# Graph attention in 16 batches: per-head packs for batch 0, and a rearranged last batch

## The chip, the cores and the metric

The kernel runs on one core of one Trainium2 chip. The metric is the device time of that core, in microseconds (us), from start to end of one execution. All times below are of the kernel before the change.

## The reference

The input is x, 16 batches of 512 nodes with 256 features, and an adjacency matrix adj of 512 x 512 for each batch. With 8 heads of 32 features the output is, for each batch:

```python
q, k, v = heads(x @ Wq), heads(x @ Wk), heads(x @ Wv)
scores = jnp.where(mask, q @ k.T / sqrt(32), -inf)       # per head, 512 x 512
attn = softmax(scores)
out = relu(concat_heads(attn @ v)) @ Wo
result = layernorm(x + out)                                # over the 256 features
```

## The kernel before

**Tiles.** A batch has G = 2 groups of HG = 4 heads, and NT = 4 tiles t of 128 nodes. A score tile is one head and one t, 128 x 512; there are 32 a batch, numbered n in the order g, t, head (`place`, L71). Each score tile is computed twice. First S (`scores`, L486, the matmul on L492) goes with queries on partitions into one of two banks ps_s, and VectorE takes each row's masked maximum (`maximum`, L746, L755; "M" below). Then S transposed (`scores_transposed`, L495, L511; "ST" below) goes into one of three banks ps_st with the mask and the maximum already in it, and ScalarE takes the exponential (L660) into probs_t, which has four slots of four heads. Before an ST tile its bank gets the mask, as a copy by ScalarE (L672), as a copy by VectorE in the last batch (L791), or as a matmul behind ST (L515) for the seven tile numbers in `UNSEEDED`. In the text "S12" is the S matmul of tile 12, "M12" its maximum.

**Precision by packs.** q and k are each split into a high part (copied by ScalarE, `copy_hi`, L681) and a low part (subtracted by VectorE, `copy_lo`, L773). `lay_out` (L403) on the SP queue moves them by six DMAs of 256 KB a group into q_pack and k_pack, where 96 partitions hold high, low and high parts interleaved; a 97th row of q_pack gets the maxima (`lay_out_max`, L416, four small DMAs). S of a group waits for all six DMAs, the first ST of a group for the maxima too.

**Behind the scores.** TensorE multiplies the probabilities by v, four heads side by side ("pv", L527), POOL adds probs_t over the four t (`sum_probs`, L887, L898), and TensorE sums those over partitions with a matrix of ones ("den", L546). VectorE turns, inverts and spreads the denominators (L799, L804, L811), POOL multiplies attn_t by them (L911), TensorE projects with w_o ("out", L602), VectorE adds x (L826) and takes statistics (L831), POOL takes the power -0.5 (L904), and ScalarE writes the rows.

**Order.** Everything is ordered by hand. Each engine runs periods -3 to 16. In period b at position pos (-1 to 31) TensorE issues ST of the tile 8 positions on (of batch b, or for the last 8 positions of batch b + 1) and S of tile pos of batch b + 1; the tables (`EXTRA`, `SCALAR_EXTRA`, `VECTOR_EXTRA`, `GPSIMD_EXTRA`, `SYNC_JOBS`) name the other jobs as (after position, job, part, batch relative to the period). Each table comes in five versions: FIRST for periods -3 and -2, SECOND for period -1, a steady one for 0 to 14, LAST for 15, END for 16. Engines take their own program in order; only semaphores tie them. In period -2 no score tile runs, so the table is there an order and nothing else. In period -1 the 32 S tiles of batch 0 run, from position 24 on beside ST0 to ST7; two idle matmuls (L619, `KEEP_BUSY`) stand behind each of S0 to S19.

**The last batch (15).** VectorE seeds the ps_st banks from tile 10 on (`by_dve`). TensorE forms its denominators directly: behind each pv it multiplies ones by the same probs_t (L537), into ps_s. `project_out_first` (L585) takes the half of the projection that group 0 gives once pv of group 1 is done. Its x comes as a second load, into adj_in.

## Time and profile before

| | us |
|---|---|
| median of 3 runs | 712.04 (711.58 to 712.62) |
| the profiled execution, its own time | 710.92 |
| span of that execution in the trace | 709.1 |
| TensorE matmul busy | 680.5 (96%) |
| VectorE busy | 588.2 (83%) |
| ScalarE busy | 579.0 (82%) |
| POOL busy | 517.9 (73%) |

Positions in the trace are given as us from the start of the span. The busy time of TensorE is modelled at the ends of its instructions, so that start-to-start distances say more than durations. A tile's maximum shows two instructions, the long one and a short read of the accumulator of 0.14 us.

### The profile page before, as it was taken

What the parts mean: (1) busy time and instruction counts of PE and PEld (TensorE: products, weight loads), DVE (VectorE), ACT (ScalarE), POOL (GpSimd) and SP (SyncE); (2) the same over time, 40 slices, a digit from 0 to 9 for tenths busy, and PEclk for the clock granted to TensorE, in tenths of its full rate; (3) what the DMA queues carried; (4) which work ended last, traced back from release to release, by engine and by line L of the source; (5) the groups of instructions that cost most, each with busy time, mean ns of one, the idle gap of its engine ahead of it and who ended that gap; (6) DMA issues with size and microseconds to landing.
All of it is one profiled execution on the core that took longest, in us unless ns stands there. A gap on an engine that the chain in (4) does not pass through costs nothing.

```text
span 709.1 us, 12630 instructions
## 1 busy us (share of the span) xinstructions
PE 680.5 (96%) x3688; PEld 408.8 (58%) x3688; DVE 588.2 (83%) x1533; ACT 579.0 (82%) x1120; POOL 517.9 (73%) x416
## 2 busy tenths in 40 slices
PE   7899999999999999999999999999999999999994
PEld 6654656565665656566565656656565665654442
DVE  4698898898989889898988989898898989887674
ACT  3169879889897988989798898979889897987752
POOL 4017897878789787878978787897878789787600
PEclk9999999999999999999999999999999999999998
DMA  7867675556758565584956657495556849552101
GB/s 237 171 172 164 165 135 136 171 119 158 165 118 210 134 169 125 156 164 119 210 135 172 123 154 164 119 210 126 165 127 165 164 119 211 120 134 47 62 29 60
DMA packets 102020, 102.81 MB, mean 145 GB/s; under 512 B 43584, under 2 KB 69184, under 8 KB 101952
## 3 DMA queue, kind: packets, MB, share of 16 engines
q1 hardware_dynamic: 100864, 100.96, 60.2%
q10 hardware_dynamic: 1088, 1.05, 0.5%
q8 instruction: 30, 0.49, 0.3%
q14 instruction: 38, 0.31, 0.2%
HBM read 34.60 MB, written 8.39 MB: 61 GB/s over the span
## 4 chain that ended last, share of the span: by engine, by line
PE 82%; DVE 8%; issue 4%; ACT 3%; DMA 1%; POOL 0%; SPq 0%; POOLq 0%; DVEq 0%; ACTq 0%
PE ps_st L511 18%; PE ps_pv L527 16%; PE ps_s L492 15%; PE ps_short L567 10%; PE ps_short L602 8%; PE ps_short L580 6%; DVE ps_s L755 5%; PE ps_short L546 4%; PE ps_st L515 3%; PE ps_short L556 2%; ACT probs_t L660 1%; DVE lo_q L775 1%; ACT ps_st L672 1%; DMA k_pack<-lo_k 1%; DVE row_max L755 1%
## 5 line engine op out<-in xcount | busy, mean ns | idle before, releaser
L755 DVE CUSTOM_DVE_ANT_0 ps_s<-ps_s,mask 128x512 f32<-128x512 f32 x512 | 350.2, 697 | 82.9 <-PE ps_s L492 77.5
L660 ACT ACTIVATE probs_t<-ps_st 128x512 f32<-128x512 f32 x512 | 302.9, 602 | 85.4 <-PE ps_st L511 70.3
L898 POOL TENSOR_TENSOR probs_sum<-probs_sum,probs_t 128x512 f32<-128x512 f32 x240 | 305.9, 1305 | 14.3 <-ACT probs_t L660 9.9
L672 ACT CAST ps_st<-mask_t 128x512 f32<-128x512 bf16 x383 | 229.4, 599 | 5.2 <-DMA mask_t<-mask 3.1
L492 PE MATMUL ps_s<-k_pack,q_pack 96*128 96x512 f32 x512 | 224.4, 438 | 4.5 <-DVE row_max L755 2.3
L511 PE MATMUL ps_st<-q_pack,k_pack 97*128 97x512 f32 x512 | 225.1, 442 | 3.4 <-ACT ps_st L672 2.4
L898 POOL TENSOR_TENSOR probs_sum<-probs_t 128x512 f32<-128x512 f32 x120 | 150.2, 1283 | 81.7 <-ACT probs_t L660 81.7
L511 PEld LDWEIGHTS ps_st<-q_pack,k_pack 97*128 97x128 f32 x512 | 96.1, 189 | 118.0 <-ACT ps_st L672 59.4
L527 PE MATMUL ps_pv<-probs_t,v_sb 128*32 128x512 f32 x1024 | 133.4, 604 | 0.1
L492 PEld LDWEIGHTS ps_s<-k_pack,q_pack 96*128 96x128 f32 x512 | 98.5, 192 | 21.3 <-DVE row_max L755 8.2
L904 POOL TENSOR_TENSOR rstd<-var_eps,minus_half 128x4 f32<-128x4 f32 x16 | 16.3, 1019 | 79.1 <-DVE var_eps L840 79.1
L755 DVE DVE_READ_ACCUMULATOR2_ANT row_max<- 128x1 fp32r x512 | 71.1, 139 | 0.0
L602 PE MATMUL ps_short<-w_o,attn_t 128*128 128x256 f32 x248 | 62.4, 383 | 2.3 <-DVE attn_t L817 0.8
L784 DVE TENSOR_SCALAR mask<-adj_in 128x512 bf16<-128x512 int32 x64 | 59.3, 929 | 1.2 <-DMA adj_in<-in_adj 1.2
L527 PEld LDWEIGHTS ps_pv<-probs_t,v_sb 128*32 128x32 f32 x1024 | 25.2, 108 | 56.5 <-issue 44.8
L602 PEld LDWEIGHTS ps_short<-w_o,attn_t 128*128 128x128 f32 x248 | 45.8, 189 | 15.3 <-issue 7.2
L911 POOL TENSOR_TENSOR attn_t<-attn_t,inv_t 128x512 f32<-128x512 f32 x30 | 38.5, 1285 | 10.5 <-DVE inv_t L811 10.5
L515 PE MATMUL ps_st<-mask_t,ident_bf 128*128 128x512 bf16 x112 | 43.9, 392 | 0.0
L546 PE MATMUL ps_short<-probs_sum,ones 128*32 128x512 f32 x240 | 32.0, 605 | 5.3 <-DVE lo_q L775 5.3
L580 PE MATMUL ps_short<-w_hi_v,x_hi 128*128 128x256 f32 x128 | 36.1, 282 | 0.9 <-DVE x_lo L769 0.9
L580 PE MATMUL ps_short<-w_lo_v,x_hi 128*128 128x256 f32 x128 | 36.1, 282 | 0.0
L580 PE MATMUL ps_short<-w_hi_v,x_lo 128*128 128x256 f32 x128 | 36.0, 281 | 0.0
(107 smaller groups left out, 736.3 us busy)
## 6 DMA issues: line engine op xcount, KB each, us to landing
adj_in<-in_adj SPq DMA_DIRECT2D x32, 512.0 KB, 3.4
q_pack<-hi_q SPq DMA_DIRECT2D x64, 256.0 KB, 4.3
k_pack<-hi_k SPq DMA_DIRECT2D x64, 256.0 KB, 5.4
q_pack<-lo_q SPq DMA_DIRECT2D x32, 256.0 KB, 4.2
k_pack<-lo_k SPq DMA_DIRECT2D x32, 256.0 KB, 5.9
x_in<-in_x SPq DMA_DIRECT2D x30, 256.0 KB, 3.0
y<-in_x SPq DMA_DIRECT2D x15, 512.0 KB, 4.3
out<-y SPq DMA_DIRECT2D x15, 512.0 KB, 3.2
```

The costliest lines, as they stand in the source:

```text
L492: pe.matmul(ps_s[n % 2][:, :], q_pack[b.parity][0:ROWS, g * HG + i, t * P:(t + 1) * P], k_pack[b.parity][0:ROWS, g * HG + i, :], start=Tru ...
L511: mm = pe.matmul(bank[:, :], k_pack[b.parity][0:ROWS + 1, g * HG + i, t * P:(t + 1) * P], q_pack[b.parity][0:ROWS + 1, g * HG + i, :], sta ...
L515: mm = pe.matmul(bank[:, :], ident_bf[:, :], mask_t[b.parity][:, t, :], start=False, stop=True, skip_group_check=True)
L527: mm = pe.matmul(ps_pv[i * DK:(i + 1) * DK, :], v_sb[b.parity][:, t, h * DK:(h + 1) * DK], probs_t[:, slot_of(g, t), i, :], start=(t == 0) ...
L546: mm = pe.matmul(bank[i * DK:(i + 1) * DK, :], ones[:, :], probs_sum[g][:, i, :], start=True, stop=True)
L567: mm = pe.matmul(bank[:, :], w[n][:, k, cols], xt[b.parity][:, k, :], start=(k == 0 and i == 0), stop=(k == KT - 1 and i == 2))
L580: mm = pe.matmul(bank[:, i * D:(i + 1) * D], xt[b.parity][:, k, at], w["v"][:, k, :], start=(k == 0 and p == 0), stop=(k == KT - 1 and p = ...
L602: mm = pe.matmul(bank[:, i * D:(i + 1) * D], attn_t[g][:, t * P:(t + 1) * P], w_o[:, g, :], start=(g == 0), stop=(g == G - 1), skip_group_ ...
L660: act.activation(probs_t[:, slot_of(g, t), i, :], ps_st[n % ST_BANKS][:, :], ACT.Exp, scale=SCALE).then_inc(probs_ready, 1)
L672: act.copy(ps_st[n % ST_BANKS][:, :], mask_t[b.parity][:, place(n)[1], :]).then_inc(mask_seeded, 1)
L755: dve.tensor_tensor_reduce(ps_s[n % 2][:, :], ps_s[n % 2][:, :], mask[b.parity][:, t, :], 1.0, -3.0e38, ALU.add, ALU.max, row_max[g][:, i ...
L898: ins = pool.tensor_tensor(probs_sum[g][:, i, :], so_far[:, i, :], probs_t[:, slot_of(g, t), i, :], ALU.add)
```

## The change

It touches only the tables of periods -3 to -1, 15 and 16 and what they call; the steady tables stay.

*Batch 0, group 0.* Its packs are laid head by head: 24 DMAs of 64 KB, 18 on SP's queue and 6 (the high parts of k for heads 0, 2 and 3) on ScalarE's, issued right behind the copy of k's high part. S tiles 0 to 15 run by head (`place_s`), each head waiting for its own six DMAs.

*Order of the start.* The low part of k is taken ahead of the masks 2 and 3 of batch 0, the low part of q of group 1 before the first maximum. The v projection of batch 0 moves from before S0 to positions 3 to 7. The mask tiles of batch 1 are made by POOL. All four mask turns are issued before the maxima are laid, and adj's second half after them.

*The last batch.* POOL sums probs_t for group 0, TensorE forms that group's denominators with one den job, and those of group 1 ahead of pv of the same slot. x isn't loaded and added: TensorE adds it to the banks of the projection by multiplying x_hi and x_lo by an identity (`add_x`, 16 matmuls of 128 columns). Spreading and normalising of group 1 go in two halves of columns, statistics and rows are read from the banks, and the store goes in two halves. VectorE, not POOL, normalises group 1 of batch 14.

```diff
+def place_s(b, n):
+    if b.off == 0 and n < NT * HG:
+        return 0, n % NT, n // NT
+    return place(n)
-SYNC_JOBS_SECOND = [("x", 1, 2), ("turn", 0, 1), ("turn", 1, 1), ("turn", 2, 1), ("adj", 1, 2), ("turn", 3, 1),
-                    ("max", 0, 1), ("pack", 0, 2), ("x", 0, 3), ("adj", 0, 3)]
+SYNC_JOBS_SECOND = [("x", 1, 2), ("turn", 0, 1), ("turn", 1, 1), ("turn", 2, 1), ("turn", 3, 1), ("max", 0, 1),
+                    ("adj", 1, 2), ("pack", 0, 2), ("x", 0, 3), ("adj", 0, 3)]
-EXTRA_SECOND = [(-1, "x_t", 0, 0, 2), (-1, "x_t", 1, 0, 2), (-1, "qk", 3, 1, 1), (-1, "v", 0, 0, 1),
-                (-1, "v", 0, 1, 1), (-1, "v", 1, 0, 1), (-1, "v", 1, 1, 1), (11, "qk", 0, 0, 2), (12, "qk", 0, 1, 2),
-                (13, "qk", 1, 0, 2), (14, "qk", 1, 1, 2), ...
+EXTRA_SECOND = [(-1, "x_t", 0, 0, 2), (-1, "x_t", 1, 0, 2), (-1, "qk", 3, 1, 1), (3, "v", 0, 0, 1),
+                (4, "v", 0, 1, 1), (6, "v", 1, 0, 1), (7, "v", 1, 1, 1), (11, "qk", 0, 0, 2), (12, "qk", 0, 1, 2),
+                (14, "qk", 1, 0, 2), (15, "qk", 1, 1, 2), ...
+EXTRA_LAST = [(-1, "den", 1, 0, -1), (1, "pv", 0, 0, 0), (1, "pv", 0, 1, 0), (4, "out", 0, 0, -1),
+              (6, "out", 0, 1, -1), (8, "pv", 0, 2, 0), (9, "out", 1, 0, -1), (11, "pv", 0, 3, 0),
+              (12, "out", 1, 1, -1), (15, "pv", 1, 0, 0), (17, "den", 0, 0, 0), (18, "pv", 1, 1, 0),
+              (19, "add_x", 0, 0, 0), (22, "add_x", 1, 0, 0), (23, "pv", 1, 2, 0), (23, "pv", 1, 3, 0),
+              (24, "out_first", 0, 0, 0), (25, "out_first", 1, 0, 0), (28, "out", 0, 0, 0)]
-GPSIMD_EXTRA_SECOND = []
+GPSIMD_EXTRA_SECOND = [(8, "mask", 0, 2), (13, "mask", 1, 2), (16, "mask", 2, 2), (29, "mask", 3, 2)]
+VECTOR_EXTRA_FIRST = [(6, "x_t", 0, 2), (8, "x_t", 1, 2), (12, "mask", 0, 2), (12, "mask", 1, 2), (13, "qk", 0, 2),
+                      (17, "qk", 1, 2), (28, "mask", 2, 2), (29, "mask", 3, 2), (31, "qk", 2, 2)]
+VECTOR_EXTRA_SECOND = [(-1, "x_t", 0, 2), (1, "x_t", 1, 2), (2, "qk", 3, 1), (13, "qk", 0, 2), (15, "max_t", 0, 1),
+                       (23, "qk", 1, 2), (31, "qk", 2, 2), (31, "qk", 3, 2)]
+VECTOR_EXTRA_LAST = [..., (15, "mean", 0, -1), (16, "turn", 0, 0), (17, "invert", 0, 0),
+                     (23, "shift", 0, -1), (23, "spread", 0, 0), (24, "attn", 0, 0), (28, "turn", 1, 0),
+                     (29, "invert", 1, 0), (30, "out", 0, 0)]
+            def lay_out_first():
+                wait_apart(sp, hi_copied, 1, sp_passed)
+                lay_head(sp, q_pack, 0, hi[0], 0)
+                lay_head(sp, q_pack, 2, hi[0], 0)
+                wait_apart(sp, lo_copied, 1, sp_passed)
+                lay_head(sp, q_pack, 1, lo[0], 0)
+                wait_apart(sp, lo_copied, 2, sp_passed)
+                lay_head(sp, k_pack, 2, lo[1], 0)
+                for h in range(1, HG):
+                    if h == 1:
+                        lay_high_parts_of_k(sp, 1)
+                    lay_head(sp, q_pack, 0, hi[0], h)
+                    lay_head(sp, q_pack, 2, hi[0], h)
+                    lay_head(sp, q_pack, 1, lo[0], h)
+                    lay_head(sp, k_pack, 2, lo[1], h)
+            def lay_out_first_too():
+                act.wait_ge(hi_copied, 2)
+                for h in (0, 2, 3):
+                    lay_high_parts_of_k(act, h)
-        def sums_alone(b):
-            return b.off == B - 1
+        def sums_alone(b, g):
+            return b.off == B - 1 and g == G - 1
+            def add_x(b, u, _, bank):
+                wait_last_bank(b)
+                ...
+                for i in range(2):
+                    t = 2 * u + i
+                    for k in range(KT):
+                        for part in (x_hi, x_lo):
+                            pe.matmul(bank[:, i * D + k * P:i * D + (k + 1) * P],
+                                      part[b.parity][:, k, t * P:(t + 1) * P], ident_r[:, :], ...)
+            def normalise_columns(b, g, a, z):
+                dve.wait_ge(pv_copied, b.count(2, g + 1))
+                dve.wait_ge(inv_den_made, b.count(2, g + 1) + (1 if a else 0))
+                dve.tensor_tensor(attn_t[g][:, a:z], attn_t[g][:, a:z], inv_t[:, a:z], ALU.mult).then_inc(attn_ready, 1)
```

## Rows read from the trace of the kernel before

**Rows 1.** Windows: window, length, busy us (count) of each engine, granted clock, DMA share, GB/s.
```profile
93.00:136.00 43.00, 42.57 (x237) 25.53 (x235) 37.47 (x99) 38.22 (x75) 35.22 (x29) 1.00 0.65 148
...
647.00:648.00 1.00, 1.00 (x9) 0.20 (x8) 0.74 (x3) 1.00 (x2) 0.43 (x2) 0.50 0.00 0
...
675.00:685.00 10.00, 9.45 (x56) 4.50 (x54) 6.95 (x13) 5.11 (x10) 0.00 (x0) 1.00 0.03 9
```
**Rows 2.** Timeline of VectorE, start: start us, us, instruction, count, idle before and releaser.
```profile
13.37 0.68 DVE L775 TENSOR_TENSOR lo_k<-ps_s,hi_k 128x512 fp32r<-128x512 f32 x1
...
21.95 0.70 DVE L755 CUSTOM_DVE_ANT_0 ps_s<-ps_s,mask 128x512 f32<-128x512 f32 x1 [5.57 <-PE ps_s L492]
...
23.45 0.70 DVE L755 CUSTOM_DVE_ANT_0 ps_s<-ps_s,mask 128x512 f32<-128x512 f32 x1
...
25.32 0.69 DVE L755 CUSTOM_DVE_ANT_0 ps_s<-ps_s,mask 128x512 f32<-128x512 f32 x1
...
38.06 0.69 DVE L755 CUSTOM_DVE_ANT_0 ps_s<-ps_s,mask 128x512 f32<-128x512 f32 x1
```
**Rows 3.** Timeline of TensorE, start: two v matmuls, S0, S12, S13 and ST0.
```profile
17.97 0.29 PE L580 MATMUL ps_short<-w_hi_v,x_hi 128*128 128x256 f32 x1
...
18.69 0.29 PE L580 MATMUL ps_short<-w_hi_v,x_hi 128*128 128x256 f32 x1
...
21.23 0.50 PE L492 MATMUL ps_s<-k_pack,q_pack 96*128 96x512 f32 x1 [1.65 <-DMA k_pack<-lo_k]
...
31.53 0.40 PE L492 MATMUL ps_s<-k_pack,q_pack 96*128 96x512 f32 x1
...
32.81 0.40 PE L492 MATMUL ps_s<-k_pack,q_pack 96*128 96x512 f32 x1
...
42.85 0.40 PE L511 MATMUL ps_st<-q_pack,k_pack 97*128 97x512 f32 x1
```
**Rows 4.** Timeline of ScalarE, start: one of its DMA issues, and k's high part.
```profile
1.24 0.52 ACTq L641 DMA_DIRECT2D probs_t<-in_wk  x1
...
11.92 0.59 ACT L685 CAST hi_k<-ps_s 128x512 fp32r<-128x512 f32 x1 [0.81 <-PE ps_s L567]
```
**Rows 5.** Timeline of the SP queue, start: last DMA of pack 0, rows of maxima.
```profile
15.39 0.62 SPq L414 DMA_DIRECT2D k_pack<-lo_k  x1
...
37.66 2.50 SPq L422 DMA_DIRECT2D q_pack<-max_t  x4
```
**Rows 6.** DMA issues of the whole run: count, KB each, median us to landing.
```profile
k_pack<-lo_k SPq DMA_DIRECT2D x32, 256.0 KB, 5.9
...
q_pack<-max_t SPq DMA_DIRECT2D x128, 2.0 KB, 1.8
```
**Rows 7.** Timeline of POOL: the sum of one t of four heads.
```profile
647.65 4.98 POOL L898 TENSOR_TENSOR probs_sum<-probs_t 128x512 f32<-128x512 f32 x4 [0.57 <-ACT probs_t L660]
```
**Rows 8.** Timeline of TensorE, last batch: den, ones, out, last ones, out.
```profile
666.52 1.06 PE L546 MATMUL ps_short<-probs_sum,ones 128*32 128x512 f32 x8
...
669.24 1.07 PE L537 MATMUL ps_s<-probs_t,ones 128*32 128x512 f32 x8
...
673.32 1.03 PE L602 MATMUL ps_short<-w_o,attn_t 128*128 128x256 f32 x4
...
694.68 1.04 PE L537 MATMUL ps_s<-probs_t,ones 128*32 128x512 f32 x8
...
698.46 1.99 PE L602 MATMUL ps_short<-w_o,attn_t 128*128 128x256 f32 x8 [0.81 <-DVE attn_t L817]
```
**Rows 9.** Timeline of VectorE at the end: turn, normalise, four statistics.
```profile
695.79 0.72 DVE L799 STREAM_TRANSPOSE den_t<-ps_s 128x512 f32<-128x512 f32 x1 [3.84 <-PE ps_s L537]
...
697.72 0.69 DVE L817 TENSOR_TENSOR attn_t<-attn_t,inv_t 128x512 f32<-128x512 f32 x1
...
701.17 1.39 DVE L831 BATCH_NORM_STATS2 stats<-adj_in 128x6 f32<-128x256 f32 x4
```
**Rows 10.** Timeline of the SP queue, end: the last store.
```profile
705.79 0.38 SPq L452 DMA_DIRECT2D out<-adj_in  x1
```

More of the change, by code:

```diff
@@ L199 @@
+VECTOR_EXTRA_END = [(8, "spread", 1, -1), (10, "attn", 1, -1), (11, "stats", 0, -1), (17, "stats", 1, -1),
+                    (20, "mean", 0, -1), (21, "out", 1, -1), (22, "shift", 0, -1), (24, "rows", 1, -1),
+                    (31, "rows", 2, -1), (31, "rows", 3, -1)]
 TABLES = {"EXTRA": (EXTRA_FIRST, EXTRA_SECOND, EXTRA, EXTRA_LAST, EXTRA_END),
@@ L390, in wait_short_bank @@
                            if (j, p, r) in SHORT and piece == 0 and bank_number(j, p) == bank
-                           and period.plus(r).exists and not own_bank(j, period.plus(r))]
+                           and period.plus(r).exists and not own_bank(j, p, period.plus(r))]
                 if period is b:
@@ L399, in wait_short_bank, with laid, lay_head, lay_high_parts_of_k @@
                 period = period.plus(-1)
+        def laid(b, g):
+            return b.count_of_parity(PACKS, PACKS) - (PACKS if b.parity == 0 and g == 0 else 0)
+        def lay_head(eng, pack, c, src, h):
+            eng.dma_start(pack[0][c:ROWS:3, h, :].bitcast(F32), src[h:P:HG, :].bitcast(F32)).then_inc(first_laid[h], 16)
+        def lay_high_parts_of_k(eng, h):
+            for c in range(2):
+                lay_head(eng, k_pack, c, hi[1], h)
         block = ctx.enter_context(nc.Block())
@@ L524, in probs_times_v @@
                     wait(pe, pv_copied, b.count(2, g))
+                if sums_alone(b, g):
+                    if t == 0:
+                        pe.wait_ge(max_done, b.count(TILES, TILES))
+                    for i in range(HG):
+                        mm = pe.matmul(bank_of("den", g, b)[i * DK:(i + 1) * DK, :], ones[:, :],
+                                       probs_t[:, slot_of(g, t), i, :], start=(t == 0), stop=(t == NT - 1))
+                    if t == NT - 1:
+                        mm.then_inc(den_ready, 1)
                 for i in range(HG):
@@ L528, in probs_times_v @@
                                    probs_t[:, slot_of(g, t), i, :], start=(t == 0), stop=(t == NT - 1))
-                if not sums_alone(b):
-                    mm.then_inc(pv_ready, 1)
-                    return
-                if t == 0:
-                    pe.wait_ge(max_done, b.count(TILES, TILES))
-                if t == NT - 1:
-                    mm.then_inc(last_pv_ready, 1)
-                for i in range(HG):
-                    mm = pe.matmul(bank_of("den", g, b)[i * DK:(i + 1) * DK, :], ones[:, :],
-                                   probs_t[:, slot_of(g, t), i, :], start=(t == 0), stop=(t == NT - 1))
                 mm.then_inc(pv_ready, 1)
             def denominators(b, g, _, bank):
-                if sums_alone(b):
+                if sums_alone(b, g):
                     return
@@ L607, in _ @@
             jobs = {"x_t": x_transposed, "qk": project_qk, "v": project_v,
-                    "out": project_out, "out_first": project_out_first, "den": denominators}
+                    "out": project_out, "out_first": project_out_first, "add_x": add_x, "den": denominators}
             def period(b):
@@ L629, in period @@
                             continue
-                        if piece == 0 and job != "out_first" and not (job == "out" and in_parts(batch)):
+                        if piece == 0 and job not in ("out_first", "add_x") and not (job == "out" and in_parts(batch)):
                             wait_short_bank(pe, b, job, part, rel)
-                        jobs[job](batch, part, piece, bank_of("out" if job == "out_first" else job, part, batch))
+                        jobs[job](batch, part, piece, bank_of("out" if job in ("out_first", "add_x") else job, part, batch))
             run_periods(pe, period)
@@ L746, in maximum @@
             def maximum(b, n):
[L747 removed]
+                g, t, i = place_s(b, n)
                 if g == 0 and i == 0:
@@ L918, in period @@
                     g, t, i = place(n)
-                    if batch.exists and i == HG - 1 and t > 0 and pos >= 0 and not sums_alone(batch):
+                    if batch.exists and i == HG - 1 and t > 0 and pos >= 0 and not sums_alone(batch, g):
                         sum_probs(batch, g, t)
```

195 lines of the change are left out of this document (113 added, 82 removed), and 2 rows, old and new, of the table EXTRA_SECOND.

## The prediction

> **What bounds the kernel now.** I read first the windows, since the change leaves the steady periods alone. In one steady period of 43 us TensorE is busy for 42.57 of them, VectorE for 37.47 [rows 1]. The middle is TensorE's. So a shift of its beginning goes through to the end unshortened, as long as the loads before it also shift, and the end adds its own gain. Two stretches are left, which I read in the timelines, engine by engine.
>
> The start, to ST0 at 42.85 [rows 3]. S0 runs at 21.23, after 1.65 us of waiting for the last piece of the pack. From M0 (21.95) on it is a loop of two engines: S(n+2) waits for M(n) in a pair of banks. Two tiles take 23.45 - 21.95 = 1.50 us, and with a low-part copy between them 25.32 - 23.45 = 1.87 [rows 2]. One such copy therefore costs 0.37 us, not its 0.6. Where TensorE has a projection piece as well, it is TensorE that sets the pace: S12 to S13 takes 32.81 - 31.53 = 1.28 us [rows 3]. M16 starts at 38.06 [rows 2], and ST0 4.8 us behind it.
>
> The end. From 666.52 to about 695.7 TensorE has hardly a gap (9.45 of 10 us in one window) [rows 1, 8]. Then follows a chain: the last denominators, turned at 695.79, normalised until 698.41, projected, x added, the statistics done at 702.56, and the store issued at 705.79 [rows 8 to 10].
>
> **Part 1, first maximum.** The low part of k no longer stands behind mask 2, which waits for adj. k's high part is copied by 12.51 [rows 4], so the low part is there at about 13.15 instead of 14.05 [rows 2]. SP issues at 0.62 us a DMA [rows 5]: q's three for head 0 are out by then, k's low part at 13.8. ScalarE issues its six at 0.52 [rows 4], head 0's two until 13.6, the last at 15.6. The first piece then lands between 1.8 us (the 2 KB rows) and 5.9 us (256 KB behind five others) after its issue [rows 6]. I take 3, as the queue holds little then; S0 could go at 16.8. But behind ScalarE's six issues stand the high part of q of group 1 (to 16.1), w_v's (16.7) and x's (17.2), and VectorE now needs all three before M0: low part of q 16.8, of w_v 17.4, of x 18.0, at 0.6 each. So M0 at **18.1**, against 21.95 now. The bound moves from the landing to ScalarE's queue. With 0.62 an issue it is 18.7, with a landing of 5.9 it is 20.4.
>
> **Part 2, M0 to M16.** I step the loop on with these rules: M follows S by 0.62, S(n+2) follows M(n) by 0.83, and TensorE needs 0.59 for S and the two idle matmuls, 0.7 more with a projection piece (1.28 less 0.59) or a v piece (18.69 - 17.97 = 0.72 for six matmuls) [rows 3]. The v pieces at positions 3, 4, 6 and 7 cost nothing before (TensorE stood idle for the pack), but here they make it the slower engine: M3 at 21.2, S8 at 25.4, that is 1.30 a position instead of 0.75. From S8 to S11 the loop recovers little (S11 27.55). With qk pieces at 11, 12, 14, 15 I get S12 28.8, S13 30.1, S15 32.0, S16 33.3, M16 **33.95**. Gain 38.06 - 33.95 = 4.1. Of the 3.85 gained at M0 the v pieces give back about 1.5; the two masks of 0.4 and a low-part copy that VectorE no longer has there, and the new place of another, bring that back. The stretch from M16 to ST0 stays 4.8 long, so ST0 at 38.75.
>
> What must be there in time: SP issues 18 + 1 + 6 DMAs, so group 1's pack is issued until about 27.2 and at 5.9 more lands at 33.1 [rows 5, 6], against S16 at 33.3. The four mask turns follow until about 32.5. The maxima, turned at about 33.5, take 2.5 us to issue and 1.8 to land: 37.9 [rows 5, 6], against 38.75. All have less than a microsecond of cover; I charge 0.3 for this. POOL's four masks are not in the trace: the nearest row is an add, 4.98 / 4 = 1.25 us [rows 7]. From half to double that they are done before POOL's first sum, for it is idle until then; nobody waits, and nothing is lost or gained up to 2.5 us each. Adj's second half is loaded later by one mask turn, and its masks are needed only in period 0. **Start: -3.8**, from -5 (no tie costs) to -1.5 (landing of 5.9 throughout).
>
> **Part 3, TensorE in the last batch.** Removed: ones times probs_t for group 0, four groups of eight at 0.93 (half of the 1.86 from pv's start to the next ST) = -3.7 [rows 8]. Added: one den of 0.99 (666.52 row), and add_x, 16 matmuls of 128 columns. A v matmul of 256 columns takes 0.12 (above), so each of them lies between 0.06 and 0.12, together 1.0 to 1.9; I take 1.4. Sum -1.3 (-1.7 to -0.8). Denominators ahead of pv in the last slot: they end one pv group earlier, -0.95. Waits: from 666.52 to 695.7 are 29.2 us. Its work is 24 ST of 0.235, 5 mask matmuls of 0.235, 16 groups of 0.93, four projections of 0.68 and one den: 25.4. So 3.8 are waits and starts after waits. Stepped through with the new tables (projections later, pv01 earlier, seeds in VectorE's new order) I find 2.1 left, -1.7 (0 to -3.4). The denominators end at about 691.7, **-4.0**.
>
> POOL's sums are the new risk here. The sums of three t take 5.1 each, from tile 7's exponential (667.3) to 682.6. den 0 stands at position 17, where I reach it at 682.7; VectorE's turn stands at 16, and the seeds of tiles 27 to 29 behind it, with ScalarE's exponentials 28 to 31 behind those. It is a tie, covered by pv11 (1.86) for the seeds.
>
> **Part 4, the chain at the end.** Before: 702.56 - 695.7 = 6.9. After: VectorE turns, inverts and normalises half in about 2.2 (full: 698.41 - 695.79 = 2.6 [rows 9]); TensorE has the last pv (0.95), the first halves of the projection (1.85, as the row of 8 for 1.99 busy) and then both second halves (1.85) back to back, 4.7 [rows 8]; only statistics of one bank follow, 2 x 0.35, with 0.15 between: 5.55. That is **-1.35**; the two adds of 0.69 go and the projection never waits for VectorE. The store is ready as before, 3.2 us after the statistics; halves give 0 to -0.4, I take 0. If reading banks instead of SBUF made rows and statistics a tenth slower, +0.2.
>
> **Sum.** -3.8 - 4.0 - 1.35 + 0.15 = **-9.0**. The span goes from 709.1 to 700.1, that execution's own time from 710.92 to 701.9. It lies 1.1 below the median of the runs; against the median I predict 712.04 - 9.0 = 703.0.
>
> **Rivals.** (a) The forecast, **703.0**, own range 701 to 705, chance 0.62. (b) The transfers take over at the start: small ones land as late as large ones and delay group 1's pack, the turns and the maxima, which all stand behind them. S16 at 35.8 instead of 33.3, gain 1.3 instead of 3.8: **705.5**, chance 0.18. For it speaks that the pack's median landing is 5.9 [rows 6] and the covers are thin; against it that each piece is a quarter of the bytes. The Trainium skill, DMA: Bandwidth & Descriptors, section Bandwidth, has a rule against this change: transfers under 64 KB are dominated by descriptors, and its table (loads from HBM) gives 138 GB/s at 64 KB and 341 at 1 MB; by that rate, an estimate, the 24 pieces take 11.4 us and this rival would be the case. No row of this trace has a 64 KB transfer. (c) The end is POOL's: sums a little later than I step them, den 0 and with it turn 0, three seeds and the last exponentials wait. With 2.5 us of it: **705.5**, chance 0.10. (d) Both: about 708, chance 0.04. (e) Slower. Each small DMA costs the rings what a large one does. Six large ones take from 11.9 (their first issue, behind hi_q) to 21.2, 1.55 each [rows 3, 5]. 24 of those need 37 us, so head 3 is complete at 49 and S16, another 9 later, at 58, not 36.5. That is +21.5, less 5.2 at the end: **728**. It decides from 0.85 us a small DMA on, where S16 passes 41.7. Against it: four 2 KB ones are issued in 2.5 us and landed 1.8 later. Chance 0.04. (f) The by-head order brings nothing since VectorE waits for ScalarE's queue anyway, and the end gains only the removed matmuls: within 1.4 us of before, chance 0.02.
>
> One thing moves the time in either direction: for some 3.5 us around 647 the granted clock was 0.50 [rows 1], the lower level of 1.2 GHz, after a little over a microsecond of gaps. It cost about 1.8 us and need not recur in the same place; before S0 TensorE now has nothing to do for 2 us. This is in the range.
>
> **How the numbers follow.** The forecast is (a). Eight times in ten: 700.3 to 707.0, which takes in (b), (c) and the bounds of the unknown costs, leaving (d) to (f) and half of their edges. A difference of 0.2% (1.4 us) is about what a measurement of this kernel can tell from no change. Faster by more: (a) to (c) and nearly all of (d), 0.93. Within: 0.03. Slower: 0.04.
>
> **What would show it.** M0 near 18 behind an x_lo and not behind a DMA; S4 to S8 paced by TensorE at 1.3; S16 released by a maximum and not by a pack (b); ST0 near 38.8. Steady windows unchanged. In the last batch den 0 without a wait on POOL (c), the last ones-matmul about 4 us nearer to the den of batch 14 (25.2 instead of 29.2), and the projection's eight second-half matmuls without a gap. The prediction is wrong if ST0 comes later than 41, or if TensorE's gaps between that den and the last pv remain at 3.8.

## The result, and the profile after

| | before | after |
|---|---|---|
| median of the runs, us | 712.01 (709.93 to 713.1) | 707.38 (705.78 to 708.43) |
| ratio to before, 95% interval | | 0.9934 [0.992, 0.9949] |
| profiled execution: own time, span | 710.92, 709.1 | 707.17, 705.4 |

The change makes the kernel 4.6 us faster. Forecast were 9.0 us and 703.0, with a range of 700.3 to 707.0, so the result lies just outside it, on the slow side. Between the two profiled executions the span is 3.7 us shorter. Landmarks read from the timelines, in us (the third column is worked out from the prediction; "warm" and "lok_all" are experiments below):

| | before | forecast | after | warm | lok_all |
|---|---|---|---|---|---|
| S0 | 21.23 | 16.8 | 18.33 | 16.14 | 15.75 |
| M0 | 21.95 | 18.1 | 21.32 | 19.82 | 16.73 |
| M16 | 38.06 | 33.95 | 38.51 | 35.64 | 33.75 |
| ST0 | 42.85 | 38.75 | 43.33 | 40.46 | 39.26 |
| first product with v (batch 0) | 51.11 | 47.3 | 52.49 | 50.25 | 47.52 |
| first denominators (batch 0) | 71.35 | 67.5 | 72.62 | 70.40 | 70.47 |
| den of batch 14 to the last ones | 28.16 | 24.2 | 25.93 | 25.94 | 25.94 |
| den of batch 14 to the end of the span | 42.58 | 37.4 | 38.8 | 38.7 | 38.8 |

("First denominators" are those of batch 0's group 0: 30 den jobs run in the trace, the last for batch 14. The expectations below call them batch 1's.)

Read down: the end gained 3.8 us of the 5.2 forecast. In this execution the start gained nothing; it lost 1.3 us up to the first denominators. From there the loss was carried along nearly unchanged (1.3 us, 1.7 at the end) for 13 batches, and shortly before the last ones 1.5 us came back, for a reason that the windows of the kernel after show. Columns as in [rows 1]:

```profile
0.00:10.00 10.00, 5.46 (x43) 4.80 (x44) 3.69 (x10) 3.49 (x5) 8.14 (x10) 0.92 0.81 262
10.00:20.00 10.00, 9.66 (x37) 7.61 (x35) 2.54 (x5) 2.28 (x5) 0.00 (x0) 0.74 0.40 144
20.00:30.00 10.00, 7.88 (x42) 7.15 (x43) 7.95 (x21) 2.04 (x4) 0.00 (x0) 0.83 0.39 140
93.00:136.00 43.00, 42.52 (x236) 26.01 (x232) 37.43 (x100) 37.55 (x74) 35.66 (x29) 1.00 0.67 148
647.00:648.00 1.00, 0.94 (x5) 0.62 (x5) 0.67 (x8) 0.93 (x3) 0.23 (x1) 1.00 0.00 0
675.00:685.00 10.00, 9.97 (x61) 4.16 (x59) 8.31 (x20) 6.52 (x12) 9.08 (x8) 1.00 0.01 2
685.00:695.00 10.00, 10.00 (x75) 4.86 (x76) 5.22 (x11) 4.27 (x9) 0.00 (x0) 1.00 0.01 2
```

The steady window is that of before (42.52 us busy beside 42.57). But the low clock at 647 of [rows 1] is gone. That is luck and no work of the change: of the fifteen traces of this study eight have it and seven don't, with it the den jobs around it are 22.8 us apart, without it 21.3. Instead the granted clock is 0.92, 0.74 and 0.83 in the first three windows, which before all had 1.00. TensorE's timeline shows where (first projection of batch 0, one of its later matmuls, a full-speed one, S0, S2):

```profile
8.94 0.80 PE L624 MATMUL ps_s<-x_hi,w_hi_q 128*128 128x512 f32 x1 [2.32 <-DVE x_lo L860]
...
9.96 0.63 PE L624 MATMUL ps_s<-x_hi,w_lo_q 128*128 128x512 f32 x1
10.38 0.63 PE L624 MATMUL ps_s<-x_hi,w_hi_q 128*128 128x512 f32 x1
...
15.59 0.40 PE L624 MATMUL ps_pv<-x_lo,w_hi_q 128*128 128x512 f32 x1
15.82 0.39 PE L624 MATMUL ps_pv<-x_hi,w_lo_q 128*128 128x512 f32 x1
...
18.33 0.40 PE L551 MATMUL ps_s<-k_pack,q_pack 96*128 96x512 f32 x1
...
22.12 0.80 PE L551 MATMUL ps_s<-k_pack,q_pack 96*128 96x512 f32 x1 [2.46 <-DVE row_max L846]
```

From 8.9 to about 15.2 the projection matmuls start 0.43 us apart instead of 0.23: the lower level, 1.2 GHz, which the clock fell to after 2.32 us with nothing to do. After 2.46 us of idleness ahead of S2 it falls again. The first of these pauses is not new: the kernel before has 1.40 us in the same place and stays at full speed. The second is, for S2 waits for a maximum that comes late. On the other engines:

```profile
12.52 0.69 DVE L866 TENSOR_TENSOR lo_q<-ps_s,hi_q 128x512 fp32r<-128x512 f32 x1 [2.74 <-ACT hi_q L774]
15.08 0.69 DVE L866 TENSOR_TENSOR lo_k<-ps_s,hi_k 128x512 fp32r<-128x512 f32 x1 [1.87 <-ACT hi_k L774]
...
20.72 0.68 DVE L860 TENSOR_TENSOR x_lo<-ps_short,x_hi 128x512 fp32r<-128x512 f32 x1
21.32 0.69 DVE L846 CUSTOM_DVE_ANT_0 ps_s<-ps_s,mask 128x512 f32<-128x512 f32 x1
```
```profile
14.46 0.59 ACT L774 CAST hi_k<-ps_s 128x512 fp32r<-128x512 f32 x1 [1.97 <-PE ps_s L624]
15.08 3.77 ACTq L425 DMA_DIRECT2D k_pack<-hi_k  x6
18.89 0.58 ACT L774 CAST hi_q<-ps_pv 128x512 fp32r<-128x512 f32 x1 [3.84 <-PE ps_st L624]
```

k's high part comes at 14.46, not 11.92 [rows 4]. ScalarE's six issues take 3.77 us, 0.63 each. M0 stands right behind an x_lo, as forecast, but at 21.32. S0 went 3 us before it, so the transfers were early enough. The DMA issues say the same (count, KB each, median us to landing):

```profile
q_pack<-hi_q SPq DMA_DIRECT2D x8, 64.0 KB, 1.9
...
k_pack<-hi_k ACTq DMA_DIRECT2D x6, 64.0 KB, 2.0
```

The end: TensorE's last part, then VectorE's and SyncE's. They answer to [rows 8 to 10].

```profile
666.60 1.06 PE L603 MATMUL ps_short<-probs_sum,ones 128*32 128x512 f32 x8
667.60 0.81 PE L570 MATMUL ps_st<-q_pack,k_pack 97*128 97x512 f32 x2
668.72 1.92 PE L594 MATMUL ps_pv<-probs_t,v_sb 128*32 128x512 f32 x16 [0.32 <-ACT attn_t L787]
...
683.89 1.06 PE L603 MATMUL ps_short<-probs_sum,ones 128*32 128x512 f32 x8
...
687.17 0.50 PE L570 MATMUL ps_st<-q_pack,k_pack 97*128 97x512 f32 x1
687.51 0.23 PE L670 MATMUL ps_short<-ident_r,x_hi 128*128 128x128 f32 x1
...
692.53 1.04 PE L588 MATMUL ps_s<-probs_t,ones 128*32 128x512 f32 x8
693.39 1.04 PE L594 MATMUL ps_pv<-probs_t,v_sb 128*32 128x512 f32 x8
694.36 1.99 PE L648 MATMUL ps_short<-w_o,attn_t 128*128 128x256 f32 x8
696.19 1.89 PE L682 MATMUL ps_short<-w_o,attn_t 128*128 128x256 f32 x8
```
```profile
693.64 0.72 DVE L887 STREAM_TRANSPOSE den_t<-ps_s 128x512 f32<-128x512 f32 x1 [4.52 <-PE ps_s L588]
...
697.26 1.63 DVE L935 BATCH_NORM_STATS2 stats<-ps_short 128x6 f32<-128x256 f32 x4 [0.65 <-PE ps_short L682]
```
```profile
702.04 0.89 SPq L504 DMA_DIRECT2D out<-adj_in  x2
```

The chain behind the last denominators does what was forecast: pv, first halves and second halves of the projection stand without a gap. From the end of the last ones (693.39, where pv starts) to the end of the statistics at 698.89 it is 5.50 us, against 6.9 before and 5.55 forecast. den 0 at 683.89 names no wait for POOL. What fell short is the stretch before it: 25.93 us between the den of batch 14 and the last ones, 24.2 forecast.

### The profile page after: what moved, and what is told of

Same layout as the page of the kernel before. It is cut to its first block, busy times and chain, and to the rows that moved or that the text cites. A ratio compares the mean times of both kernels' runs of the same rounds, so it can differ in the third digit from the quotient of the medians.

```text
span 705.4 us, 12661 instructions
## 1 busy us (share of the span) xinstructions
PE 679.3 (96%) x3680; PEld 412.0 (58%) x3680; DVE 586.7 (83%) x1530; ACT 578.6 (82%) x1121; POOL 539.7 (77%) x431
## 4 chain that ended last, share of the span: by engine, by line
PE 82%; DVE 8%; issue 4%; ACT 3%; DMA 2%; ACTq 1%; DVEq 0%; SPq 0%; POOLq 0%; POOL 0%
PE ps_st L570 18%; PE ps_pv L594 16%; PE ps_s L551 14%; PE ps_short L624 10%; PE ps_short L682 8%; PE ps_short L637 6%; DVE ps_s L846 5%; PE ps_short L603 4%; PE ps_st L574 2%; PE ps_short L613 2%; DVE lo_q L866 1%; ACT probs_t L739 1%; ACT ps_st L751 1%; DMA k_pack<-lo_k 1%; PE ps_s L624 1%
## 5 line engine op out<-in xcount | busy, mean ns | idle before, releaser
L1005 POOL TENSOR_TENSOR probs_sum<-probs_sum,probs_t 128x512 f32<-128x512 f32 x248 | 315.8, 1303 | 13.9 <-ACT probs_t L739 9.4
L1005 POOL TENSOR_TENSOR probs_sum<-probs_t 128x512 f32<-128x512 f32 x124 | 155.6, 1284 | 43.5 <-ACT probs_t L739 43.5
L551 PEld LDWEIGHTS ps_s<-k_pack,q_pack 96*128 96x128 f32 x512 | 98.6, 193 | 18.7 <-DVE row_max L846 7.0
L875 DVE TENSOR_SCALAR mask<-adj_in 128x512 bf16<-128x512 int32 x60 | 57.2, 955 | 0.0
```

The source lines that it names most:

```text
L551: pe.matmul(ps_s[n % 2][:, :], q_pack[b.parity][0:ROWS, g * HG + i, t * P:(t + 1) * P], k_pack[b.parity][0:ROWS, g * HG + i, :], start=Tru ...
L1005: ins = pool.tensor_tensor(probs_sum[g][:, i, :], so_far[:, i, :], probs_t[:, slot_of(g, t), i, :], ALU.add)
```

## The experiments

Each was timed beside the kernel before, and each run has its mean granted clock. The kernel before ran in 709.4 to 709.8 at 0.997 (five runs), 710.7 to 711.4 at 0.994 and 711.5 to 712.7 at 0.992, so that 0.0025 less of mean clock goes with about 1.3 us more. One stretch like that at 647 is worth just that: a clock of 0.83 over 10 us lowers the mean by 0.0024. The kernel after had 705.78 at 0.992 and 707.2 to 708.4 at 0.989 to 0.990.

**One part alone.** start_only has the change's tables FIRST and SECOND and what they call, with the old last batch; end_only has its tables LAST and END, with the old start. Two of the places, against the kernel after:

```diff
# start_only
-        def sums_alone(b, g):
-            return b.off == B - 1 and g == G - 1
+        def sums_alone(b):
+            return b.off == B - 1
...
# end_only
-    if b.off == 0 and n < NT * HG:
-        return 0, n % NT, n // NT
     return place(n)
...
-                if b.off == 0 and g == 0:
-                    lay_out_first()
-                    return
```

> Only the start of the change, on the last batch as before. Theory A (the trace of the changed kernel: TensorE at the lower clock from 9 to 15 us and again from 22 to 25 ate the gain): ratio to before about 1.000, 0 to 0.5 us slower or faster, M0 near 21.3, ST0 near 43.3, mean granted clock about 0.990. Rival B (the profiled run was unlucky, the start usually gains its 3.8 us): 3 to 4 us faster, about 708, and the clock above 0.993.

> Only the last batch of the change, on the start as before. Theory A: it carries the whole gain, 3.5 to 4.5 us faster than before (ratio about 0.994). Rival B: only the part that my step by step sum left over, 0.5 to 1.5 us.

Measured: start_only 711.04, ratio 0.9976 [0.9965, 0.9987]; end_only 708.49, 0.9949 [0.9936, 0.9962]. So the end carries most of it: Theory A holds for end_only. For start_only neither expectation does. The start alone is 1.3 us faster in the median, where 3.8 were forecast, and 1.5 to 2 us faster at equal clock (709.1 to 709.3 at 0.994, where the kernel before has 710.7 to 711.4). The two ratios multiply to 0.9925, the whole change has 0.9934: within the intervals they add up, and most of what is missing is missing in the start. start_only's profile had M0 at 19.82, ST0 at 40.71 and the first product with v at 50.79, after a first pause of 1.85 us. Its clock was 0.94 and 0.89 in the first two windows and 1.00 in the third, where the kernel after had 0.92, 0.74 and 0.83, with the same tables up to there: how long the clock stays low differs from one execution to the next.

**warm: is it the clock?** Idle matmuls fill the two pauses of TensorE:

```diff
             def project_qk(b, u, k, bank):
+                if b.off == 0 and u == 0 and k == 0:
+                    for _ in range(40):
+                        pe.matmul(ps_pv[:, 0:P], ident_bf[:, :], ident_bf[:, :], start=True, stop=True)
...
+                    if b.off == -1 and pos == 2:
+                        for _ in range(8):
+                            pe.matmul(ps_st[ST_BANKS - 1][:, :], w_hi["q"][:, 0, 0:P], x_hi[0][:, 0, :], ...)
```

> The whole change, with 40 idle matmuls of 128 columns between the transposes of batch 0 and its first projection, and 8 of 512 columns between S1 and S2, in gaps where TensorE waited anyway. Theory A (the lower clock ate the gain of the start): the projections run at full rate, M0 near 18.8, ST0 near 39.8, 3 to 4 us faster than the changed kernel, about 704. Rival (the start is bound by ScalarE's queue and the loop of banks whatever the clock): within 1 us of the changed kernel.

Measured: 705.36, 0.9903 [0.9889, 0.9917], the best median of all kernels that compute everything. Its windows:

```profile
0.00:10.00 10.00, 7.90 (x82) 7.80 (x83) 3.85 (x10) 3.69 (x5) 8.15 (x10) 1.00 0.74 246
10.00:20.00 10.00, 9.43 (x45) 7.22 (x44) 4.13 (x8) 3.74 (x7) 0.00 (x0) 1.00 0.51 182
20.00:30.00 10.00, 9.31 (x55) 8.04 (x56) 8.60 (x25) 1.17 (x2) 2.08 (x2) 1.00 0.64 186
```

The three windows are at 1.00, M0 comes at 19.82 and M16 15.82 us behind it; the prediction had 33.95 - 18.1 = 15.85. So in the kernel after the clock added 1.4 us to the loop from M0 to M16 and 1.5 ahead of it. Of the expected 3 to 4 us against the kernel after 2.0 came. At the same mean clock of 0.992 nothing is left of them (706.5 for warm, 705.78 in one run of the kernel after), as must be if the gain is the clock's: the comparison at equal clock takes out what the idle matmuls are there for. Against start_only's profile warm has M0 at the same time and ST0 only 0.25 us earlier, so in an execution whose clock is low for a short time only, filling the pauses gives little. And while 2.9 us are won at M16 and ST0 against the kernel after, 2.2 are left at the first denominators.

**warm_act2: ScalarE's queue.** Head 0's two parts of k are issued first, those of heads 2 and 3 after x's high part:

```diff
-                for h in (0, 2, 3):
-                    lay_high_parts_of_k(act, h)
+                lay_high_parts_of_k(act, 0)
...
+                if b.off == 1 and u == 1:
+                    for h in (2, 3):
+                        lay_high_parts_of_k(act, h)
```

> As the one with the idle matmuls, and ScalarE issues only head 0's two DMAs at once and those of heads 2 and 3 behind its copies of x of batch 1. If ScalarE's six issues (3.8 us) hold up M0: M0 another 1.5 to 2.5 us sooner, ST0 and the end 1 to 2 us sooner. If the pack's landing or the later loop bounds: no difference (within 0.3 us).

Measured: 706.48, 0.9914 [0.9902, 0.9926], no better than warm. M0 is at 17.17, so ScalarE's queue did hold it. Yet ST0 is at 40.74, for S16 now waits for the last piece of group 1's pack:

```profile
16.45 0.50 PE L551 MATMUL ps_s<-k_pack,q_pack 96*128 96x512 f32 x1 [0.41 <-DMA k_pack<-lo_k]
35.21 0.50 PE L551 MATMUL ps_s<-k_pack,q_pack 96*128 96x512 f32 x1 [1.22 <-DMA k_pack<-lo_k]
```

That is rival (b)'s wait, though not by its reason: each small piece lands in 2 us. What is late is SyncE's queue, which issues 18 of them, one adjacency load and then the pack. A second thing holds the early M0, and it is of the experiments' own making. The eight idle matmuls between S1 and S2 take 1.86 us. In warm they fill a wait. In every variant with M0 near 17 they are in the way; in lok_all, below, S2 starts at 18.90, right behind them and 2.2 us after M0, where the loop needs 0.83:

```profile
17.04 2.02 PE L700 MATMUL ps_st<-x_hi,w_hi_q 128*128 128x512 f32 x8
```

A variant with the early M0 and without these eight was not run.

**warm_kb, the base of the rest.** warm with idle matmuls behind S0 to S23 instead of S19 (`KEEP_BUSY` 20 to 24). On it stand three more. warm_kb_act2_adj adds warm_act2's edit and sends the pack ahead of the adjacency load:

```diff
-SYNC_JOBS_FIRST = [("x", 1, 2), ("adj", 1, 2), ("pack", 0, 2), ("adj", 0, 3), ("pack", 1, 2), ("x", 0, 3)]
+SYNC_JOBS_FIRST = [("x", 1, 2), ("adj", 1, 2), ("pack", 0, 2), ("pack", 1, 2), ("adj", 0, 3), ("x", 0, 3)]
```

> As the one with idle matmuls, and the pair of idle matmuls stands behind S0 to S23, not S0 to S19. In that one the granted clock fell again at about 41 us, behind the four S tiles without them. Theory A (each low stretch is paid for in full where TensorE is the bound): that stretch is gone, 1 to 1.7 us faster than it in the runs that had it, ST0 unchanged at 40.5. Rival: the clock falls later instead, and the time stays within 0.5 us.

> On top of that, ScalarE issues head 0's two DMAs first and four later, and SP loads adj of batch 1 behind the pack of group 1 instead of ahead of it. If the pack of group 1 (SP's queue and its landing) is what the earlier M0 ran into (S16 waited 1.22 us for it): S16 at about 34.0 without that wait, ST0 near 39.2, 1 to 1.5 us faster than without the two edits. If another of the three chains (mask turns, rows of maxima) takes over at once: ST0 within 0.4 us of 40.5 and no gain.

Measured: warm_kb 706.38, 0.992 [0.9901, 0.9938], a mixture of 704.03 to 705.81 at a clock of 0.997 and more and 707.0 at 0.994 to 0.995. Its profile has 1.00 in all windows up to 640, so the low stretch at 41 us is gone, but the median is not under warm's 705.36. warm_kb_act2_adj 707.56, 0.9943 [0.9925, 0.9961]. The second gets ST0 to 39.38, 1.3 earlier than warm_kb (40.64), and loses all of it at one wait, S of batch 1's first tile. This row of warm_kb and then that of warm_kb_act2_adj:

```profile
49.69 0.49 PE L551 MATMUL ps_s<-k_pack,q_pack 96*128 96x512 f32 x1 [0.96 <-DMA k_pack<-lo_k]
```
```profile
49.96 0.50 PE L551 MATMUL ps_s<-k_pack,q_pack 96*128 96x512 f32 x1 [2.45 <-DMA k_pack<-lo_k]
```

The kernel before has no such wait, the one after 0.33. The scores came earlier, batch 1's pack did not.

**The last batch.** warm_kb_noaddx drops the 16 matmuls with the identity (it leaves x out of the last batch's result). warm_kb_pesums gives group 0's denominators back to TensorE's ones; POOL sums nothing:

```diff
# warm_kb_noaddx
-              (19, "add_x", 0, 0, 0), (22, "add_x", 1, 0, 0),
# warm_kb_pesums
-            return b.off == B - 1 and g == G - 1
+            return b.off == B - 1
```

> As the first of this group but without the 16 matmuls that add x in the last batch: x is left out of that batch's sums, so its rows come out without the residual. Prediction's price: 1.4 us (1.0 to 1.9). If TensorE is without gaps there, the time falls by what the trace of the changed kernel shows for them, 1.9 us. If something else is bound, by under 0.5.

> As the first of this group, but TensorE forms group 0's denominators of the last batch with ones again (four groups of eight), POOL doesn't sum. If the last batch is bound by TensorE's work: slower by 3.7 less one den of 1.0, 2.4 to 3.0 us. If POOL's sums (15 us to den 0) had become a bound: under 1.5 us slower, or faster.

Measured, from the den of batch 14 to the last ones: warm_kb 25.96, warm_kb_noaddx 24.63, warm_kb_pesums 28.90; the distances to the end of the span differ by as much. (Medians 704.98, 0.9912 [0.9891, 0.9934], and 709.97, 0.9973 [0.9958, 0.9987].) Adding x costs 1.3 us in place, and POOL's sums save 2.9. Both terms of the sum were right: 1.4, and 3.7 - 0.99 = 2.7. add_x's own rows take 1.88 us in the kernel after (687.51 to 688.36 and 689.15 to 690.18); without them 0.5 of that goes to longer distances elsewhere.

**Batch 1's pack sooner.** lok moves the copies of batch 1's k forward (before the change VectorE's was at 15). lok_all joins it with the edits of warm_kb_act2_adj and moves one more adjacency load behind the pack; lok_all_ident also makes the rounded identity in batch 0's period:

```diff
# lok, on warm_kb
-                       (23, "qk", 1, 2), (31, "qk", 2, 2), (31, "qk", 3, 2)]    # VECTOR_EXTRA_SECOND
+                       (17, "qk", 1, 2), (31, "qk", 2, 2), (31, "qk", 3, 2)]
-                       (12, "qk", 0, 2), (19, "qk", 1, 2), ...                  # SCALAR_EXTRA_SECOND
+                       (12, "qk", 0, 2), (16, "qk", 1, 2), ...
# lok_all, on lok with the edits of warm_kb_act2_adj
-                    ("adj", 1, 2), ("pack", 0, 2), ("x", 0, 3), ("adj", 0, 3)]  # SYNC_JOBS_SECOND
+                    ("pack", 0, 2), ("adj", 1, 2), ("x", 0, 3), ("adj", 0, 3)]
# lok_all_ident, on lok_all
-                if in_parts(b):
+                if b.off == 0:
                     act.wait_ge(idents_made, 1)
```

> warm_kb with batch 1's copies of k moved four to six places forward (ScalarE's hi_k 19 to 16, VectorE's lo_k 23 to 17), nothing else. If what clips the start's gain is the landing of batch 1's first pack behind its late lo_k copy: SyncE's k part of that pack goes out with no pause after its q part (41.3 instead of 42.04), the wait of S of batch 1's tile 0 (0.96 in warm_kb at 49.69) falls to 0.2 to 0.4, and the first product with v starts at 49.4 to 49.6 instead of 50.11; time 0.5 to 0.7 us under warm_kb at the same mean granted clock. Rival: the pack is bound by SyncE's issues of maxima, adjacency and q parts alone (35.4 to 41.3 without a gap); then the wait stays at 0.7 to 1.0 and the first product at 50.1. Second rival: the wait goes and the first product starts earlier, but the steady part absorbs it and the time stays.

> lok with all three clips of the start removed together: ScalarE lays head 0's parts first and heads 2 and 3 later, SyncE's adjacency loads go behind the pack of group 1 of batch 0 and behind the pack of group 0 of batch 1. If the start is a chain of three such ties, M16 comes at 34.2, the first transposed score at 39.4 (both as in warm_kb_act2_adj), the wait of batch 1's tile 0 is under 1 us instead of 2.45, and the first product with v starts at 48.2 to 48.9: 1.2 to 1.9 us under warm_kb at equal clock, 702.8 to 703.5 at 0.997. If there is a further tie behind (the masks by GpSimd that wait for the adjacency, the copies of projections), the first product stays at 49.4 or later and the time within 0.5 of lok's.

> lok_all with ScalarE's copy of the identity (0.35 us, made for adding x by TensorE) moved from the start of the last batch's period to that of batch 0. It delayed the copy of attn_t and by that the first product of the last stretch by 0.32 us. If TensorE is bound there by its work, 0.3 us are gained from den of batch 14 on (25.96 to the last ones in warm_kb and after becomes 25.6); if the idle time only moves to the next wait (the probabilities of batch 15), nothing is gained. At the start nothing moves: at equal clock 0 to 0.3 us under lok_all.

Measured: lok 707.0, 0.9927 [0.9911, 0.9944]; lok_all 707.05, 0.9939 [0.9924, 0.9953]; lok_all_ident 706.83, 0.9938 [0.9923, 0.9953]. In lok the wait falls to 0.42 and the first product to 49.87, half of what was expected; its single run at 0.997 took 704.14, as warm_kb's best. In lok_all the wait is gone, and the first product comes at 47.52, 3.6 us before that of the kernel before: the forecast start is there. But the first denominators come at 70.47, not earlier than in warm_kb (70.24), and the median isn't under warm_kb's 706.38. In between, in TensorE's timeline of lok_all and then in its windows:

```profile
55.71 0.50 PE L570 MATMUL ps_st<-q_pack,k_pack 97*128 97x512 f32 x1 [0.57 <-DMA q_pack<-max_t]
57.90 1.09 PE L613 MATMUL ps_short<-ident,x_in 128*128 128x128 f32 x4 [1.45 <-DMA x_in<-in_x]
```
```profile
55.00:60.00 5.00, 2.98 (x10) 2.21 (x10) 2.99 (x7) 2.97 (x7) 4.86 (x5) 0.79 0.85 230
60.00:65.00 5.00, 5.00 (x28) 2.28 (x27) 3.00 (x8) 3.71 (x9) 4.86 (x5) 0.87 1.11 225
```

Maxima and x were late because on SyncE's queue they stood behind an adjacency load that waited for masks, and POOL makes those. SyncE of lok_all, then POOL:

```profile
40.78 0.53 SPq L492 DMA_DIRECT2D adj_in<-in_adj  x1
41.42 0.43 SPq L480 DMA_DIRECT2D x_in<-in_x  x1
51.39 0.37 SPq L492 DMA_DIRECT2D adj_in<-in_adj  x1
51.87 2.48 SPq L474 DMA_DIRECT2D q_pack<-max_t  x4
54.46 0.51 SPq L480 DMA_DIRECT2D x_in<-in_x  x1
```
```profile
47.38 3.92 POOL L1021 TENSOR_SCALAR mask<-adj_in 128x512 bf16<-128x512 int32 x2 [9.41 <-DMA adj_in<-in_adj]
```

The identity's move takes 0.1 us off the last batch (den of batch 14 to the last ones 25.82 beside 25.94), not the 0.32 of the wait at 668.72: the time shows up again at the next starts. At the start, where nothing was to move, its profile has the first product at 48.06 and the first denominators at 72.24, 1.8 us later than lok_all's. The two waits of lok_all are there again (0.57 and 1.29 us), but behind them the granted clock from 60 to 70 is 0.78 and not 0.94. Two profiles of nearly the same start can differ by that much, so differences below 1 us between single landmarks decide little here.

**lok_act2_adj and lok_all_adj3: another order on SyncE's queue.** The first is lok_all with `("adj", 1, 2)` back ahead of `("pack", 0, 2)`. The second is lok_all with the load at 51.39 moved behind maxima and x:

```diff
-                    ("pack", 0, 2), ("adj", 1, 2), ("x", 0, 3), ("adj", 0, 3)]
+                    ("pack", 0, 2), ("adj", 1, 2), ("x", 0, 3)]
...
+                    if b.off == 0 and job == "x" and part == 1:
+                        load_adj(Batch(2), 0)
```

> lok_all with the adjacency load for batch 2 back ahead of batch 1's pack on SyncE's queue, as in warm_kb. In lok_all it was sent 2.1 us later, so GpSimd's masks of batch 2 and with them the next adjacency load came later (51.39 instead of 47.12), and the maxima and x stood behind that one: two waits of TensorE of 0.57 and 1.45 us at 55.7 and 57.9, and a granted clock of 0.79 and 0.87 in the stretches 55 to 60 and 60 to 65. If that tie is what took the start's gain back, the first product with v comes at 47.5 to 48.2, both waits are gone, and batch 1's denominators of group 0 come at 68.0 to 68.6 instead of 70.24 in warm_kb and 70.47 in lok_all: 1.6 to 2.2 us under warm_kb at equal clock (702.4 to 703.0 at 0.997). Rival: with the adjacency load ahead of it the pack's 0.6 us return as a wait of batch 1's tile 0 and the clock dips once all the same: denominators at 69.3 to 70, and the time within 0.7 of warm_kb's.

> lok_all with the adjacency load of batch 2's first half taken from ahead of batch 0's second maxima and of x on SyncE's queue to right behind them. In lok_all that load waited until 51.39 for GpSimd's masks (3.94 us for two) and held the maxima (51.87) and x (54.46), and TensorE waited 0.57 and 1.45 us at 55.7 and 57.9 and then ran at a granted clock of 0.79. If SyncE's queue in its order is the only thing left that takes the start's gain back: maxima at 48.8 to 49.3, x at about 51.3, neither wait of TensorE over 0.4, no low clock between 55 and 65, batch 1's denominators of group 0 at 67.6 to 68.6 (70.47 in lok_all, 70.24 in warm_kb), and 1.6 to 2.6 us under warm_kb at equal clock (701.9 to 703.0 at 0.997). Rival: the adjacency load itself is the tie: it lands at 55.7 to 56.7, VectorE's first mask of batch 2 (55.24 in lok_all) waits for it with the maxima behind it, TensorE waits 1 us or more for a maximum near 57, and the denominators come at 69.3 or later.

Measured: 706.1, 0.9936 [0.9922, 0.9949], and 707.99, 0.9945 [0.9926, 0.9963]. In both the rival held in kind, with later denominators than it gave in the first case. In lok_act2_adj the adjacency load waits on the queue until 38.05 for POOL's masks of batch 1, the pack behind it lands late, and S of batch 1 waits 1.78 us; the first product comes at 49.61, the denominators at 71.04. In lok_all_adj3 maxima and x are out in time (49.95 and 52.54), and now the adjacency itself is late. VectorE, then TensorE:

```profile
57.67 1.47 DVE L886 TENSOR_SCALAR mask<-adj_in 128x512 bf16<-128x512 int32 x1 [1.29 <-DMA adj_in<-in_adj]
```
```profile
59.86 0.79 PE L553 MATMUL ps_s<-k_pack,q_pack 96*128 96x512 f32 x1 [1.98 <-DVE row_max L857]
```

The clock dips with it (0.67 from 60 to 65), and the first denominators come at 71.87. One run of it took 702.3 at 0.996, the shortest of the study; the other ten 706.3 to 709.9 at 0.990 to 0.994.

## Why the prediction was wrong

**Where the 9.0 went.** In the two profiles the start was forecast at -3.8 and came out at +1.3, the end at -5.2 and came out at -3.8; the missing low clock at 647 gave back 1.5 that nobody had forecast. Two steps failed: the start's term, by the clock, by ScalarE's queue and by loads that did not move, and Part 3's term for waits.

**The opening claim** is half right: "a shift of its beginning goes through to the end unshortened, as long as the loads before it also shift". The steady periods do carry a shift unshortened: warm is 0.95 us ahead of the kernel before at the first denominators and 0.91 ahead 500 us later. The condition failed, and it was never worked out: only batch 0's loads were stepped, not those of batch 1 and 2. SyncE's queue is issuing from 15 to 47 us with pauses of about 1.5 us at most, and its pack parts land some 4 to 6 us later. M16 and ST0 can be moved forward by 4.3 and 3.6 us (33.75 and 39.26 in lok_all), nearly as forecast. But the first denominators lie between 69.98 and 72.24 in all experiments with the change's start, while the first product with v ranges from 47.52 to 50.79. The wait changes its name each time: batch 1's pack, x, the adjacency. Of 3.8 us for the start the best profile (lok) kept 1.4 at the first denominators. That the last limit is the one adjacency buffer with its load of 4 to 5 us and POOL's masks behind one another is the reading of three traces and not shown: no variant brought the gain back, and a second buffer was not tried.

**Part 1.** The sequence was right: M0 waits for ScalarE's queue and not for a landing. M0 came at 21.32 instead of 18.1, and three sizes make up the 3.2. ScalarE's issue takes 0.63 to 0.69 us (3.77 and, in warm, 4.13 for six), not the 0.52 of a load from [rows 4]: 1.0 us more for six in warm. SP's 0.62 [rows 5] was the nearer row for such a pattern, and was named as the other end (M0 18.7). The copies of k came 0.7 us later even at full clock (12.60 in warm beside 11.92). The third is the clock: 1.9 us at k's high part (14.46 beside 12.60), 1.5 at M0. A landing took 2.0 instead of 3, which brought nothing, since it did not bind.

**The clock** was named, but as something that "moves the time in either direction" within the range. It got no term in the sum. The kernel after has two pauses (2.32 and 2.46 us) in front of TensorE's own critical work, and a mean clock of 0.989 to 0.990 in five of six runs where the kernel before had 0.991 to 0.994 in most. The 1.5 us at M0 and 1.4 on to M16 are read against warm's trace. In the median filling the pauses gives less, 2.0 us.

**Part 2.** M0 to M16 was forecast at 15.85 and took 15.82 in warm, M16 to ST0 4.8 and 4.82. The hit on M0 to M16 stands only for a late M0: with M0 near 17 it took 17.02 (lok_all), 1.2 more, and there the idle matmuls alone held S2 by 1.3. "The new place of another" low-part copy was charged nothing; it delays batch 1's pack in warm_kb by 0.7 us, of which lok gets back 0.24 at the first product. POOL's masks take 1.92 to 1.94 us each, inside 0.6 to 2.5. "Nobody waits" is right for the kernel after and wrong as soon as the start is as fast as forecast: the adjacency's load waits for them, and what stands behind it on SyncE's queue.

**Part 3** gave -2.2 instead of -4.0, and the failed term is the third, "-1.7" for waits. The other terms held: ones against den 2.9 measured (2.7), x 1.3 (1.4), denominators ahead of pv as seen. They make -2.25, and measured were 28.16 - 25.93 = 2.23. The sum took 25.4 us of work from 29.2 and called the rest "waits and starts after waits". In the kernel before, TensorE's timeline names only two idle times in that stretch, and in a third place three ST take 1.24 us up to the mask matmul at 675.24, where three of 0.235 would take 0.7:

```profile
674.00 1.40 PE L511 MATMUL ps_st<-q_pack,k_pack 97*128 97x512 f32 x3
...
684.26 0.73 PE L511 MATMUL ps_st<-q_pack,k_pack 97*128 97x512 f32 x2 [0.55 <-DVE ps_st L791]
...
690.93 0.50 PE L511 MATMUL ps_st<-q_pack,k_pack 97*128 97x512 f32 x1 [0.20 <-ACT probs_t L660]
```

The distances from start to start, gone through one by one, show more. Before, four ST are followed 0.3 to 0.7 us too late, each at a wait (for VectorE's seed of a bank, for probs_t, or for ScalarE's copy of attn_t): 1.8 us together. The other 2 us come in steps of 0.1 to 0.3 wherever the kind of matmul changes. An ST behind a group of eight is followed 0.34 us later, not 0.235 (687.17 to 687.51 above), one behind a projection 0.42 or 0.51. The kernel after has 1.25 in three such waits and again 2 us at the changes of kind. So the waits fell by 0.6 and not by 1.7, and x's own rows, 0.5 us longer than their price of 1.4, use that up. By this reading the 2 us were never waits. Whether an order with fewer changes of kind would save some of them was not tried.

**Part 4** held: 5.5 instead of 6.9, forecast 5.55. The statistics took 0.41 each, not 0.35. **Rivals.** (b) and (c) have the nearest number, 705.5, but the reason of (b) is refuted, "small ones land as late as large ones", and with it (e): 64 KB landed in 1.9 to 2.1 us where 256 KB took 4.2 to 6.0. The rule of the Trainium skill, DMA: Bandwidth & Descriptors, section Bandwidth, that transfers under 64 KB are dominated by descriptors, did not decide here; its table is of loads from HBM, and no run here shows one of 64 KB. What the 24 small ones did cost is queue time: at 0.6 us of issue each, the issue and not the landing sets the pace. (c) is refuted: POOL was done at 683.2, the den ran at 683.89, and without POOL's sums the end was 2.9 us longer.

## What to carry to other kernels

A start that gets faster moves the deadlines of everything that the same queue sends afterwards: before a gain is carried to the end, step each queue through the next two periods and name the first load that doesn't move. Time that an engine's sum of ideal pitches doesn't explain is not yet a wait; the timeline names the longer idle times only, so look at the distances from start to start as well. What is left in small equal steps at every change of kind is the price of this mixture of instructions and no wait; that a new order saves it has to be shown. A pause in front of TensorE's critical work costs more than its length when the clock falls with it. Have the mean clock of each run beside its time before believing a difference of 1 or 2 us; but where the variant acts by the clock itself, as warm does, compare medians, for equal clock takes its effect away. And in a variant with fillers, ask whether the pause they fill is still there.
